# Node attention on 8 cores: the last blocks multiplied in another order, the last rows finished in pairs of groups, and the bounds check moved behind the third pair

### What is the reference?

```python
in_fts = context @ W_common.T
left = in_fts @ w_left + b_left
right = in_fts @ w_right + b_right
logits = left[:, None] + right[None, :]
logits = jnp.where(logits >= 0, logits, 0.2 * logits)
logits = jnp.where(adj <= 0.0, -jnp.inf, logits)
y = relu(softmax(logits, axis=-1) @ x)
out = layernorm(x + y)      # over the 256 features, eps 1e-5
```

### Which lines change?

The last four blocks no longer have the groups outermost throughout: blocks 58 and 59 take all 8 groups, blocks 60 and 61 are multiplied for groups 0 to 5 as they arrive, then each of these groups takes blocks 62 and 63, and groups 6 and 7 take all four. The rows are finished in batches (0, 1), (2, 3), (4, 5), (6), (7), with one reciprocal, one residual, one root and one shift for a batch; each reciprocal stands behind the residual of the batch ahead of it. All quotients are on ScalarE. The bounds check is cut in two: one part after the moments of batch (4, 5), the other after those of (6). The last two pieces' masks are made block by block, and the last piece is loaded by two transfers. In each chunk the third `words` comes ahead of the next chunk's dot products. The diff, cut to its core:

```diff
-    LAG = 2
+    TAIL = 6
+    BATCHES = ((0, 1), (2, 3), (4, 5), (6,), (7,))
+    NB = len(BATCHES)
+    BATCH_OF = {g: k for k, batch in enumerate(BATCHES) for g in batch}
...
             def load_piece(a):
                 if a >= NAB:
                     sp.wait_ge(s_mm, PB * (a - NAB + 1))
+                if a == NP - 1:
+                    for s in range(PB):
+                        sp.dma_start(ring[:, a % NAB, s, :], adj[a][:, s, :]).then_inc(s_adjl[s], 16)
+                    return
                 sp.dma_start(ring[:, a % NAB, :, :], adj[a]).then_inc(s_adj[a % NAB], 16)
...
+            def roots(turn, k):
+                g, e = BATCHES[k][0], BATCHES[k][-1] + 1
+                pool.wait_ge(s_mv, turn * G + e)
+                nc.gpsimd.tensor_scalar(st[:, g:e, 9], st[:, g:e, 8], EPS, None, ALU.add).then_inc(s_ve, 1)
+                pool.wait_ge(s_ve, turn * NB + k + 1)
+                nc.gpsimd.tensor_tensor(st[:, g:e, 10], st[:, g:e, 9], power[:, 0:e - g], ALU.pow).then_inc(s_rstd, 1)
...
             for jb in range(CB, JB - CB):
                 x_high_ready(jb)
                 pe.wait_ge(s_word, jb + 1)
-                block(jb, range(G if jb < JB - CB - LAG else G - 1)).then_inc(s_mm, 1)
+                block(jb, range(G)).then_inc(s_mm, 1)
+            for jb in range(JB - CB, JB - PB):
+                x_high_ready(jb)
+                pe.wait_ge(s_word, jb + 1)
+                block(jb, range(TAIL))
             for g in range(G):
-                for jb in range(JB - CB - (LAG if g == G - 1 else 0), JB):
+                for jb in range(JB - PB if g < TAIL else JB - CB, JB):
                     x_high_ready(jb)
                     pe.wait_ge(s_word, jb + 1)
                     m = block(jb, [g], last=(jb == JB - 1))
...
+            def keep_last(jb):
+                a, s = divmod(jb, PB)
+                if a < NP - 1:
+                    act.wait_ge(s_adj[a % NAB], 16 * (a // NAB + 1))
+                else:
+                    act.wait_ge(s_adjl[s], 16)
+                nc.scalar.activation(piece(jb), piece(jb), ACT.Relu, scale=KEEP).then_inc(s_keepl, 1)
...
+            def finish(turn):
+                for g in range(6):
+                    quotient(turn, g)
+                normalise(turn, 0)
+                normalise(turn, 1)
+                quotient(turn, 6)
+                normalise(turn, 2)
+                normalise(turn, 3)
+                quotient(turn, 7)
+                normalise(turn, 4)
+                normalise(turn, 5)
+                normalise(turn, 6)
...
                     squares(c)
                 exponentials(c)
-                if c > 1:
+                if c == NCH - 1:
+                    keep_last(JB - CB)
+                    keep_last(JB - CB + 1)
+                elif c > 1:
                     keep(PPC * c)
                 high(c)
-                keep(PPC * c + 1)
+                if c == NCH - 1:
+                    keep_last(JB - PB)
+                    keep_last(JB - PB + 1)
+                else:
...
             def words(jb):
                 dve.wait_ge(s_tlo, jb // CB + 1)
-                dve.wait_ge(s_keep, (jb - CB) // PB + 1)
+                if jb < JB - CB:
+                    dve.wait_ge(s_keep, (jb - CB) // PB + 1)
+                else:
+                    dve.wait_ge(s_keepl, jb - (JB - CB) + 1)
                 w = piece(jb)
                 nc.vector.scalar_tensor_tensor(out=w, in0=arow[:, :], scalar=t[:, jb:jb + 1], in1=w, op0=ALU.max,
...
                 low(c, (2, 3))
+                words(c * CB + 2)
                 if c + 1 < NCH:
                     right_dots(c + 1)
                     clip(c + 1)
-                words(c * CB + 2)
                 words(c * CB + 3)
...
-            def reciprocal(n):
-                dve.wait_ge(s_grp, n + 1)
-                nc.vector.reciprocal(st[:, n % G, 0:1], ps[:, n % G, D:D + 1]).then_inc(s_rd, 1)
-            def moments(n, unscale=None):
-                yg, sg = y[:, n % G, :], st[:, n % G, :]
-                turn, g = divmod(n, G)
-                if g == G - 1:
-                    dve.wait_ge(s_rd, n + 1)
-                    if turn:
-                        dve.wait_ge(s_store, 16 * G)
-                    nc.vector.tensor_scalar(yg, ps[:, g, 0:D], sg[:, 0:1], 0.0, ALU.mult, ALU.max).then_inc(s_lquo, 1)
-                    dve.wait_ge(s_lquo, turn + 1)
-                else:
-                    dve.wait_ge(s_quo, turn * (G - 1) + g + 1)
-            dve.wait_ge(s_const, 6)
-            dve.wait_ge(s_dot, JB)
-            dve.wait_ge(s_sq, 2 * NCH)
-            nc.vector.tensor_reduce(stat[:, 0:1], r[:, :], AX.X, ALU.max).then_inc(s_chk, 1)
...
-            nc.vector.tensor_reduce(seen[0:1, 7:8], seen[0:1, 0:4], AX.X, ALU.max).then_inc(s_flag, 1)
+            def bounds_by_row():
+                dve.wait_ge(s_const, 6)
+                dve.wait_ge(s_dot, JB)
+                dve.wait_ge(s_sq, 2 * NCH)
+                nc.vector.tensor_reduce(stat[:, 0:1], r[:, :], AX.X, ALU.max).then_inc(s_chk, 1)
...
+            def bounds():
+                dve.wait_ge(s_chk, 5)
...
+            def reciprocal(turn, k):
+                g, e = BATCHES[k][0], BATCHES[k][-1] + 1
+                dve.wait_ge(s_grp, turn * G + e)
+                nc.vector.reciprocal(st[:, g:e, 0], ps[:, g:e, D]).then_inc(s_rd, 1)
+            def residual(turn, k, unscale):
+                g, e = BATCHES[k][0], BATCHES[k][-1] + 1
+                dve.wait_ge(s_quo, turn * G + e)
+                nc.vector.scalar_tensor_tensor(out=y[:, g:e, :], in0=y[:, g:e, :],
+                                               scalar=1.0 if unscale is None else unscale,
+                                               in1=xown[:, g // CB, g % CB:g % CB + e - g, :], op0=ALU.mult,
                                                op1=ALU.add).then_inc(s_res, 1)
-                dve.wait_ge(s_res, n + 1)
-                nc.vector.bn_stats(sg[:, 1:7], yg).then_inc(s_bn, 1)
-                dve.wait_ge(s_bn, n + 1)
-                nc.vector.bn_aggr(sg[:, 7:9], sg[:, 1:7]).then_inc(s_mv, 1)
-            def shift(n):
-                sg = st[:, n % G, :]
-                dve.wait_ge(s_rstd, n + 1)
-                nc.vector.scalar_tensor_tensor(out=sg[:, 11:12], in0=sg[:, 7:8], scalar=-1.0, in1=sg[:, 10:11],
+            def moments(turn, k):
+                dve.wait_ge(s_res, turn * NB + k + 1)
+                for i in BATCHES[k]:
+                    nc.vector.bn_stats(st[:, i, 1:7], y[:, i, :]).then_inc(s_bn, 1)
+                for i in BATCHES[k]:
+                    dve.wait_ge(s_bn, turn * G + i + 1)
+                    nc.vector.bn_aggr(st[:, i, 7:9], st[:, i, 1:7]).then_inc(s_mv, 1)
+            def shift(turn, k):
+                g, e = BATCHES[k][0], BATCHES[k][-1] + 1
+                dve.wait_ge(s_rstd, turn * NB + k + 1)
+                nc.vector.scalar_tensor_tensor(out=st[:, g:e, 11], in0=st[:, g:e, 7], scalar=-1.0, in1=st[:, g:e, 10],
                                                op0=ALU.mult, op1=ALU.mult).then_inc(s_nmr, 1)
-            def finish(first, unscale=None):
-                for g in range(G - 1):
-                    reciprocal(first + g)
-                    if g >= 1:
-                        moments(first + g - 1, unscale)
-                    if g >= 2:
-                        shift(first + g - 2)
-                moments(first + G - 2, unscale)
-                reciprocal(first + G - 1)
-                shift(first + G - 3)
-                moments(first + G - 1, unscale)
-                shift(first + G - 2)
-                dve.wait_ge(s_rstd, first + G)
+            def finish(turn, unscale=None):
+                reciprocal(turn, 0)
+                for k in range(NB):
+                    residual(turn, k, unscale)
+                    if k + 1 < NB:
+                        reciprocal(turn, k + 1)
+                    moments(turn, k)
+                    if k >= 1:
+                        shift(turn, k - 1)
+                    if turn == 0 and k == NB - 3:
+                        bounds_by_row()
+                    if turn == 0 and k == NB - 2:
+                        bounds()
+                dve.wait_ge(s_rstd, turn * NB + NB)
```

More of the change, by code:

```diff
@@ L124, in build @@
         bias = wsmall[:, 2 * HB:2 * HB + 2]
-        power, zero = small[:, 0:1], small[:, 1:2]
+        power, zero = small[:, 4:6], small[:, 1:2]
         ps = stack.enter_context(nc.psum_tensor("accumulators", [P, G, BANK], F32))
@@ L169, in build @@
         s_keep = sem("masks_ready")
+        s_keepl = sem("last_masks_ready")
+        s_adjl = [sem(f"last_adjacency_in{k}") for k in range(PB)]
         s_half = sem("first_words_of_first_groups_ready")
@@ L178, in build @@
         s_rd = sem("reciprocal_ready")
-        s_quo = sem("quotient_ready")
-        s_lquo = sem("last_quotient_ready")
+        s_quo = sem("quotients_ready")
         s_res = sem("residual_ready")
@@ L304, in _ @@
```

(115 more changed lines are left out.)

### What did one profiled run look like?

How to read it: one execution, slowest core, us unless ns; L and a number is a source line. 1 busy time by engine, 2 the same in 40 slices (tenths; PEclk the granted TensorE clock), 3 DMA queues, 4 the chain that set the end, 5 groups by cost and what they waited for, 6 DMA issues and landing times.

```text
span 209.8 us, 4319 instructions; the slowest of 8 cores (207.2 to 209.8 us)
## 1 busy us (share of the span) xinstructions
PE 183.3 (87%) x1576; PEld 154.5 (74%) x1576; DVE 178.3 (85%) x478; ACT 121.7 (58%) x216; POOL 8.1 (4%) x28
## 2 busy tenths in 40 slices
PE   0877489899999999989899999999799999886960
PEld 0334378788888888878788878878688888664850
DVE  2199999999989889888899888878997988997881
ACT  2056587668574747466483928474756657570551
POOL 2000000000000000000000000000000000000461
PEclk9999999999999999999999999999999999996998
DMA  5999999999999999999999999999999999300032
GB/s 126 299 330 319 357 317 337 336 353 329 358 315 330 355 344 334 333 327 321 352 336 353 324 338 319 324 351 349 334 339 347 344 309 347 154 3 0 28 103 83
DMA packets 10681, 60.63 MB, mean 289 GB/s; under 512 B 1312, under 2 KB 2336, under 8 KB 4512
## 3 DMA queue, kind: packets, MB, share of 16 engines
q1 hardware_dynamic: 10656, 60.30, 85.7%
HBM read 59.25 MB, written 1.05 MB: 287 GB/s over the span
## 4 chain that ended last, share of the span: by engine, by line
DMA 50%; PE 23%; DVE 14%; SPq 4%; issue 3%; ACT 3%; POOL 1%; POOLq 0%; DVEq 0%
DMA adjacency_words<-in_adj 21%; DMA context_ring<-in_ctx 15%; DMA x_ring<-in_x 14%; PE accumulators L357 8%; PE accumulators L361 7%; PE accumulators L358 7%; DVE adjacency_words L648 4%; DVE dot_products L586 4%; SPq L226 2%; DVE x_pairs L640 2%; DVE adjacency_words L679 2%; ACT adjacency_words L470 1%; ACT adjacency_words L466 1%; SPq L240 1%; SPq L235 1%
## 5 line engine op out<-in xcount | busy, mean ns | idle before, releaser
L357 PE MATMUL accumulators<-x_pairs,adjacency_words 128*128 128x257 f16 x512 | 118.5, 274 | 11.6 <-DVE adjacency_words L648 7.7
L358 PE MATMUL accumulators<-x_pairs,adjacency_words 128*128 128x257 f16 x512 | 118.5, 274 | 0.0
L648 DVE SCALAR_TENSOR_TENSOR adjacency_words<-row_words,column_words,adjacency_words 128x1024 f32<-128x1024 f32 x60 | 75.6, 1281 | 6.6 <-ACT adjacency_words L466 6.5
L361 PE MATMUL accumulators<-x_pairs,adjacency_words 128*128 128x257 f16 x512 | 72.7, 274 | 0.0
L466 ACT ACTIVATE adjacency_words<-adjacency_words 128x2048 f32<-128x2048 f32 x30 | 57.2, 1908 | 17.5 <-DMA adjacency_words<-in_adj 17.2
L357 PEld LDWEIGHTS accumulators<-x_pairs,adjacency_words 128*128 128x128 f16 x512 | 50.3, 98 | 22.0 <-issue 13.6
L361 PEld LDWEIGHTS accumulators<-x_pairs,adjacency_words 128*128 128x128 f16 x512 | 50.4, 98 | 6.5
L358 PEld LDWEIGHTS accumulators<-x_pairs,adjacency_words 128*128 128x128 f16 x512 | 50.3, 98 | 6.3
L586 DVE SCALAR_TENSOR_TENSOR dot_products<-context_ring,v_right 128x512 f32<-128x512 f32 x64 | 40.6, 687 | 4.5 <-DMA context_ring<-in_ctx 4.3
L494 ACT ACTIVATE squares<-x_ring 128x512 f32<-128x512 f32 x28 | 17.4, 622 | 34.4 <-DMA x_ring<-in_x 34.4
L640 DVE SCALAR_TENSOR_TENSOR x_pairs<-x_ring,x_factors_scaled,x_pairs 128x256 f16<-128x256 f32 x56 | 24.5, 479 | 0.0
(11 more groups left out here) (67 smaller groups left out, 82.9 us busy)
## 6 DMA issues: line engine op xcount, KB each, us to landing
adjacency_words<-in_adj SPq DMA_DIRECT2D x32, 1024.0 KB, 30.4
context_ring<-in_ctx SPq DMA_DIRECT2D x16, 1024.0 KB, 30.7
x_ring<-in_x SPq DMA_DIRECT2D x14, 512.0 KB, 29.8
own_x<-in_x SPq DMA_DIRECT2D x2, 512.0 KB, 13.6
out_rows<-rows_out SPq DMA_DIRECT2D x8, 128.0 KB, 2.7
w_common_rows<-in_w_common SPq DMA_DIRECT2D x1, 512.0 KB, 4.7
eight_vectors_and_biases<-in_w_small SPq DMA_DIRECT2D x1, 3.0 KB, 1.7
```

What stands on the lines that cost most here:

```text
L357: nc.tensor.matmul(ps[:, g, 0:D + 1], hi, X[:, 0, 0:D + 1], start=first, stop=False)
L358: nc.tensor.matmul(ps[:, g, 0:D + 1], lo, X[:, 0, 0:D + 1], start=False, stop=False)
L361: return nc.tensor.matmul(ps[:, g, 0:D + 1], hi, X[:, 1, 0:D + 1], start=False, stop=last)
L648: nc.vector.scalar_tensor_tensor(out=w, in0=arow[:, :], scalar=t[:, jb:jb + 1], in1=w, op0=ALU.max, op1=ALU.min).then_inc(s_word, 1)
```

### How fast was the old version?

| what | before |
|---|---|
| device time, median of 3 runs | 211.93 us (211.79 to 212.4) |
| the profiled execution: own time / span of its slowest core | 211.89 us / 209.8 us |
| spans of the 8 cores | 207.2 to 209.8 us |
| busy TensorE / VectorE / ScalarE / GpSimd | 183.3 / 178.3 / 121.7 / 8.1 us |
| mean busy share of the DMA engines up to 180 us | about 0.9 |
| mean of a words instruction, 128x1024 (L648) | 1281 ns |
| mean of a quotient on ScalarE, 128x256 (L499) | 462 ns |
| chain that ended last: DMA / TensorE / VectorE | 50% / 23% / 14% of the span |

### What did the forecast say?

VectorE was to bound the tail: first residual 193.0 + three pairs 6.15 + check 2.4 + group 6 1.2 + last group 0.95 = 203.7 us, against 204.84; so 211.9 - 1.1 = 210.8 us, range 209.6 to 212.2.

### What happened to the run time?

The kernel now needs 1.2% less time.

| what | before | after |
|---|---|---|
| device time, median | 211.97 us (10 runs, 211.46 to 212.47) | 209.42 us (8 runs, 208.71 to 210.91) |
| ratio to before | | 0.9881, 95% interval 0.9857 to 0.9906 |
| profiled execution: own time / span of its slowest core | 211.89 / 209.8 us | 209.72 / 207.5 us |
| stretch: first mask of the last chunk to end of the last words, 8 cores | 8.48 to 8.49 us | 7.70 to 8.05 us (six cores within 0.01 of 7.70) |
| tail: end of the last words to start of VectorE's last normalisation | 14.05 to 15.26, median 14.85 us | 12.94 to 12.96 us |

The kernel became 2.5 us faster, just outside the range given (209.6 to 212.2 us). The last three lines are read from the timelines of all eight cores; "stretch" and "tail" are used in this sense from here on. A tail "from the start of the last two words", as the expectations count it, is 2.47 us longer.

The account below looks back on a forecast made before the run.

Parts of the forecast that it names:

- TensorE busy, at full clock, and no longer the limit: End of stream: blocks 60 and 61 multiplied early keep TensorE busy at full clock, done near 197 us instead of 201.
- The sum that gave 210.8 us: VectorE's tail from first residual to last aggregation: 203.7 us against 204.84, so the end comes 1.1 us earlier.
- VectorE becomes the limit and never waits from the first residual on: Tail: VectorE idles until the first pair is summed and divided, starts its residual at 193.0 us, then never waits.
- Three pairs at 2.05 us each: VectorE's tail: each pair estimated at 2.05 us, under twice 1.2, since two groups share wide residual, reciprocal and shift.
- The half masks save a few tenths: End of the words: half-piece masks save a few tenths, so words are done near 190.6 us instead of 190.85.
- Words ahead of the dot products are neutral: Each chunk of the stream: the new words order should change nothing, as DMA bounds the stream.
- The check now stands in a stretch that VectorE limits: Tail: the bounds check, 2.4 us, moves from free VectorE time into its bound stretch.
- The way to the other side: Tail: clock still falls, first pair 1.0 us later, a pair costs 2.4 us; end about 212.9 us; slower 0.12.

### Why the prediction named the mechanism and gave less than half the gain

The prediction put the kernel at 210.8 us, 1.1 less than before; it took 209.42, 2.5 less. The main cause of the 2.5 us is that TensorE no longer sets the pace of the tail (the stretch from the last words to VectorE's last normalisation), so that a shorter loop on VectorE can pay. TensorE multiplies blocks 60 and 61 while VectorE still makes words, keeps its full clock, and ends 6.57 us behind the last words instead of about 11.8. The changed kernel with TensorE's old order alone put back took 217.33 us against 215.66 for the kernel before on the same chip (ratio 1.0063), and its tail was 17.19 us against 12.95.

Of the 1.90 us by which the tail's median fell (14.85 to 12.95), 0.80 is the clock: with the new order alone in the kernel before, the ratio was 0.9951 and the tail 14.05 us on all eight cores, and 14.05 was also the tail of the one core before whose granted clock stayed at 1.00. The other 1.10 is VectorE's loop. With the bounds check put back ahead of the first reciprocal the tail was 12.18 us, so the loop (pairs, one wide residual, the last group's quotient on ScalarE, the reciprocals' place) brings 1.87 by difference, and the check's new place gives 0.77 back. The half masks end the words up to 0.78 us earlier (8.48 to 7.70 from the last chunk's first mask). In all that is 2.7 us at most, against 2.5 measured on the slowest cores; the two profiled slowest cores differ by 2.20 in the tail and by 0.19 in the end of the words.

Point by point:

- **TensorE busy, at full clock, and no longer the limit: right.** The granted clock stood at 1.00 in the two windows from 188 to 194.2 us, where it had been 0.97 and 0.50, and the last matmul ended at 197.2 us as forecast. That it had ended at 201 before was a misreading of a window's edge; it had ended at 202.95. The sum that gave 210.8 us did not use it. With TensorE's new order alone the clock stayed at 1.00 on all eight cores too. The Trainium skill, "TensorE: Matmul & The Clock Gate", Part 1, says that throttled is the default state and that activity releases it; the trace agrees in its direction: 0.50 was granted in the window behind 2.2 idle us of 3, and 1.00 where those idle microseconds were filled. But one core of the eight before idled for the same 2.2 us of 3 and was granted 1.00 behind them, so the idle time alone does not decide it here.
- **VectorE becomes the limit and never waits from the first residual on: right.** That residual was forecast at 193.0 us and started at 193.07; the only wait marked behind it is the last root's. The agreement is partly luck: the sums of the first pair came 0.14 us later behind the words than forecast (1.34 against 1.2), and reciprocal and quotients took 0.13 less (1.07 against 1.2).
- **Three pairs at 2.05 us each: wrong in size, the step that failed.** A pair took 1.68 to 1.72 us, so that the three took 5.10 us where 6.15 had been put. That is 1.05 of the 1.27 us by which the last aggregation came earlier than forecast (202.43 against 203.7); the last two groups' steps and the check make up the rest. With the measured pair the same sum gives about 209.7 us. The estimate took little off twice a single group. A pair has seven VectorE instructions where two groups have ten, one wide residual costs 0.73 us to the next moments against two of 0.44, and its two moments run back to back (0.75 us for both), where in a single group the moments are followed by an aggregation that waits for them (0.46 each). With eight batches of one group, two groups took 2.32 us and the tail was 0.85 us longer. The Trainium skill, "VectorE: DVE Perf Modes", Rules for kernel authors, advises to minimise the count of VectorE's operations, not of semaphores, and not to fuse for speed. The trace agrees on the count and differs on the rest: one wide residual saves 0.15 us against two narrow ones, and two moments with no wait between them start 0.32 us apart, where an instruction that waits for the one ahead starts after 0.46.
- **The half masks save a few tenths: wrong in size.** The sum took 0.25 us off the end of the words; with whole masks put back, the stretch from the last chunk's first mask to the end of the words was 8.47 to 8.49 us on all cores, and with half masks 7.70 on the six cores where ScalarE waits for the landing: 0.78. That the words ended at 190.66 us on the slowest core, where 190.6 was forecast, is luck: the first mask started 0.24 us later there than on the slowest core before, and the stretch was 8.05, as ScalarE did not wait for the landing.
- **Words ahead of the dot products are neutral: wrong.** In the changed kernel with the third words of each chunk behind the dot products again the ratio was 0.9954 (on another chip) against 0.9881, and the tail 1.32 us longer, because TensorE then still owes some 12 more matmuls when the last words are done. In one profiled execution of each, the last words came no later without it. The sum had this gain in it unseen: it took 9 matmuls to the first pair, which is so only without that backlog.
- **The check now stands in a stretch that VectorE limits: right, and overstated.** With it ahead of the first reciprocal the tail was 0.77 us shorter and the ratio 0.9831. It takes 2.3 us, but 1.0 of them cannot hide in front either and some 0.5 had filled waits behind.
- **The way to the other side** (the clock still falls, a pair costs twice a single group) did not come: no clock loss before TensorE was done, and 1.68 us for a pair, not 2.4.

The parts do not add up one by one: undone singly from the changed kernel they cost 4.2 (TensorE's order), 1.3 (words order), 0.85 (pairs) and -0.8 us (the check), because each hides or uncovers the others. What stays open is how much of the time's spread comes from when the last data land: the last words ended between 187.9 and 190.7 us on the eight cores after, and 188.2 to 191.4 before, and no experiment touched that. Nor were the place of the reciprocals and the last group's quotient on ScalarE (0.51 us of VectorE before) tried by themselves. Why one core in eight kept its clock is not shown.

### What carries over to other kernels?

When two engines run nearly level to the end of a tail, freeing one shows only what the other does not need. Price the second engine's loop by its own starts, with joined instructions counted from a wide instruction's row and not from twice the narrow one. Compare the cores of one profile as well: here a single core that had kept its clock showed what the clock was worth, before any experiment. Batching paid here only with the producer ahead; with the producer as the limit, a batch waited for its last member and an early reciprocal held up finished work behind it. Put checks that nobody waits for into the wait for the first result, and look at what the producer still owes at the moment the last input is made, since work reordered far ahead of the tail shows up there.

### What did the runs show of the hardware?

- Two moments instructions (128x256) with no wait between them took 0.75 us together, the second starting 0.32 us behind the first (0.75 - 0.43), while an aggregation that waits for the moments ahead of it starts 0.46 us behind them. By that difference, a wait on the same engine's last result costs about 0.14 us here (an estimate: the instruction that follows is not of the same kind).
- Once no other engine limits it, VectorE's tail is the same to 0.02 us on eight cores (12.94 to 12.96 us), though the cores reach it up to 2.8 us apart. Before, the seven cores with a granted clock of 0.50 to 0.68 in the first 3.2 us of it had tails of 14.59 to 15.26 us, and the one core at 1.00 had 14.05, though TensorE had idled there for 2.2 of the 3 us ahead of it as on the slowest core.
- The kernel before took 211.97, 215.66 and 212.21 us on the three chips used, a spread (3.7 us) wider than the effect of the change.
